# Negated row maxima of an attention kernel: turned by VectorE and DRAM rather than by TensorE, pieces 8 slots ahead

### Which function is being tuned?

```python
# x (4, 256, 512), ctx (4, 1601, 512); 32 query heads and 8 key heads of 16
q = (layernorm(x) @ Wq).reshape(4, 256, 32, 16)
k = (ctx @ Wk).reshape(4, 1601, 8, 16);  v = (ctx @ Wv).reshape(4, 1601, 8, 16)
scores = q . k * 16 ** -0.5            # each key head serves 4 query heads
out = softmax(scores) @ v @ Wo
x = x + out
x = x + experts(layernorm(x))          # 16 experts of 56, top 2
```

### Which lines change?

The transposition on TensorE and the two VectorE instructions behind it go. GpSimd splits the negated maxima (128 x 8) into a high and a low part, side by side in a 128 x 32 tile whose other 16 columns are zero. VectorE transposes this tile in squares of 32 x 32. SyncE stores the result to DRAM (16 KB), waits for the store, and loads the two parts into the rows of qs from there. The place in the order where VectorE turns the maxima is the third pair of the group behind (TURN_MAX_AT) instead of the fourth, and all pieces run 8 slots ahead instead of 6, so that 9 pairs of the second group instead of 7 are made in the projection stage. The numbering of the pieces is simpler, as the maxima take no bank any more. The tile tick is moved and widened, and GpSimd zeroes the unused columns at the start.

```diff
@@ -51,11 +51,13 @@
 SROWS = KROWS + 2
 HALF = QC // 2
 ROWS = 64
-FIRST_AHEAD = 6
+FIRST_AHEAD = 8
 PLACES = 2
 BEHIND = 2
 FIRST_PAIRS = PAIRS * FIRST_AHEAD // TILES
-EARLY = PAIRS + 1 + FIRST_PAIRS
+EARLY = PAIRS + FIRST_PAIRS
+TURN_MAX_AT = 2
+SQUARE = 32
 KB = 1024
...
@@ -537,6 +539,8 @@
     def vector(dve):
         dve.sem_inc(k.rows_free, 3)
+        for i in range(2):
+            dve.sem_inc(k.max_stored[i], 16)
         def turn(n, j):
             if n >= N_JOBS:
...
@@ -646,9 +650,10 @@
     operands(0)
     piece_max = [sb(f"piece_max{i}", [P, UNITS], F32) for i in range(2)]
+    tick = k.at("tick", [P, 3], AT_NUMBERS + 64)
     neg_max = [sb(f"neg_max{i}", [P, NQ], F32) for i in range(2)]
-    max_hi = [sb(f"max_hi{i}", [NQ, P], F32R) for i in range(2)]
-    max_lo = [sb(f"max_lo{i}", [NQ, P], F32R) for i in range(2)]
+    max_parts = [sb(f"max_parts{i}", [P, SQUARE], F32R) for i in range(2)]
+    max_rows = [sb(f"max_rows{i}", [P, SQUARE], F32R) for i in range(2)]
     operands(1)
     assert base[0] - k_base(nc) <= AT_EARLY_END
     operands(2)
...
@@ -677,7 +681,11 @@
     rows_ready = sem("rows_ready")
     rows_free = sem("rows_free")
     max_ready = sem("max_ready")
+    max_hi = sem("max_hi")
     max_split = sem("max_split")
+    max_zero = sem("max_zero")
+    max_turned = sem("max_turned")
+    max_stored = [sem(f"max_stored{i}") for i in range(2)]
     scores_ready = sem("scores_ready")
     probs_ready = sem("probs_ready")
     v_ready = sem("vg_ready")
...
@@ -716,22 +724,15 @@
         g, i = g + 1 + ahead, i + 1 + ahead
         steps = []
         for u in units(part, place):
-            if u == 3 and not (last and i > FOUR):
+            if u == TURN_MAX_AT and not (last and i > FOUR):
                 steps.append((g - 1, i - 1, "max"))
             if not (last and i >= FOUR):
                 steps.append((g, i, u))
         return steps
-    def index(g, step, last=False):
-        if step == "max":
-            return PAIRS + (PAIRS + 1) * g + (3 if not last else 0)
-        if isinstance(g, int) and g == 0:
-            return step
-        return PAIRS + (PAIRS + 1) * (g - 1) + step + (step >= 3)
-    FIRST_STEPS = ([(0, step) for step in range(PAIRS)] + [(1, step) for step in range(3)] + [(0, "max")]
-                   + [(1, step) for step in range(3, FIRST_PAIRS)])
+    def index(g, step):
+        return PAIRS * g + step
     def turn_slots(last):
...
@@ -768,10 +765,20 @@
                 nc.gpsimd.tensor_copy(vg[i % 2][0:rows, t0:t1, 0:HD],
                                       src.rearrange("p o t d -> p (o t) d")).then_inc(v_ready, 1)
-        def after():
-            nc.gpsimd.tensor_tensor(tick[:], k.eps[:], k.eps[:], ALU.add)
+        def after(n=0):
+            nc.gpsimd.tensor_tensor(tick[:, n:n + 1], k.eps[:], k.eps[:], ALU.add)
+        def split_max(g, i):
+            pool.wait_ge(max_ready, g + 1)
+            after(1)
+            hi, lo = (max_parts[i % 2][:, NQ * n:NQ * (n + 1)] for n in range(2))
+            nc.gpsimd.tensor_copy(hi, neg_max[i % 2][:]).then_inc(max_hi, 1)
+            pool.wait_ge(max_hi, g + 1)
+            after(2)
+            nc.gpsimd.tensor_tensor(lo, neg_max[i % 2][:], hi.bitcast(F32), ALU.subtract).then_inc(max_split, 1)
         def divide(h):
...
@@ -787,6 +794,14 @@
             after()
             nc.gpsimd.tensor_tensor(here[1], att[:], here[0].bitcast(F32), ALU.subtract).then_inc(att_lo, 1)
+        for i in range(2):
+            nc.gpsimd.memset(max_parts[i][:, 2 * NQ:].bitcast(F32), 0.0).then_inc(max_zero, 1)
+        pool.wait_ge(max_zero, 2)
+        split_max(0, 0)
+        pool.wait_ge(k.kq_ready, k.all_kq)
+        for i in range(2):
+            nc.gpsimd.memset(vg[i][:, :, HD:], 1.0).then_inc(vg_ones, 1)
+        pool.wait_ge(vg_ones, 2)
         pool.sem_inc(att_ready, 1)
         pool.sem_inc(att_lo, 1)
         pool.wait_ge(k.v_free, k.first_v + 1)
...
@@ -805,14 +820,18 @@
             copy(h, i + 2)
         for i in range(FOUR):
+            split_max(i + 1, i + 1)
             copy_next(0, i)
         with pool.Fori(1, TURNS - 1) as h:
             for i in range(FOUR):
+                split_max(FOUR * h + i + 1, i + 1)
                 copy_next(h, i)
                 if i == 2:
                     divide(h - 1)
-        for i in range(FOUR - 2):
-            copy_next(TURNS - 1, i)
+        for i in range(FOUR - 1):
+            split_max(GROUPS - FOUR + i + 1, i + 1)
+            if i < FOUR - 2:
+                copy_next(TURNS - 1, i)
         divide(TURNS - 2)
         divide(TURNS - 1)
...
@@ -834,12 +853,17 @@
             sp.dma_start(qs[i][at + 2 * HD:at + KROWS, :].bitcast(F32).rearrange("r (h q) -> r h q", q=S),
                          heads[:, 0, :].rearrange("(h d) q -> d h q", d=HD)).then_inc(loaded[i], 16)
-    def put_max(sp, g, i, last=False):
-        sp.wait_ge(rows_free, index(g, "max", last) + 1 + 3)
-        for n, src in enumerate((max_hi, max_lo)):
-            sp.dma_start(qs[i % FOUR][KROWS + n::ROWS, :].bitcast(F32).rearrange("a (j q) -> a j q", q=P),
-                         src[i % 2][:].bitcast(F32)).then_inc(max_loaded[i % FOUR], 16)
+    def put_max(sp, g, i, turn=0):
+        at = k.max_dram[i % 2]
+        sp.wait_ge(max_turned, g + 1)
+        sp.dma_start(at.rearrange("j (b q) -> b j q", q=SQUARE), max_rows[i % 2][:].bitcast(F32)
+                     ).then_inc(max_stored[i % 2], 16)
+        sp.wait_ge(max_stored[i % 2], 16 * (2 * turn + i // 2) + 32)
+        for n in range(2):
+            sp.dma_start(qs[i % FOUR][KROWS + n::ROWS, :].bitcast(F32),
+                         at[NQ * n:NQ * (n + 1), :].rearrange("(a j) q -> a (j q)", a=2)
+                         ).then_inc(max_loaded[i % FOUR], 16)
     def sync(sp):
         def put_pv(h, i):
...
@@ -912,15 +936,11 @@
         sp.wait_ge(inv_loaded, 32 * TURNS)
     def early_step_pe(pe, n):
-        g, step = FIRST_STEPS[n]
+        g, step = divmod(n, PAIRS)
         pe.wait_ge(rows_free, n + 3)
         rows_of_pe(pe, g, g, step, early_bank, LOADS)
     def rows_of_pe(pe, g, i, step, bank, all_loaded):
-        if step == "max":
-            pe.wait_ge(max_ready, g + 1)
-            pe.transpose(bank[0:NQ, 0, 0:P], neg_max[i % 2][:], k.ident[:]).then_inc(rows_ready, 1)
-            return
         if step == 0:
             pe.wait_ge(loaded[i % FOUR], all_loaded)
         for half in range(2):
...
@@ -930,14 +950,16 @@
                            ks[i % FOUR][rows, STARTS[piece]:STARTS[piece] + PIECE], start=True, stop=True)
         mm.then_inc(rows_ready, 1)
-    def rows_step_pe(pe, g, i, step, last=False):
-        pe.wait_ge(rows_free, index(g, step, last) + 2)
-        rows_of_pe(pe, g, i, step, row_bank[index(i, step, last) % 2],
+    def rows_step_pe(pe, g, i, step):
+        if step == "max":
+            return
+        pe.wait_ge(rows_free, index(g, step) + 2)
+        rows_of_pe(pe, g, i, step, row_bank[step % 2],
                    LOADS * (g // FOUR + 1) if isinstance(g, int) else LOADS // FOUR * (g - i % FOUR) + LOADS)
     def tensor(pe):
-        def rows_step(g, i, step, last=False):
-            rows_step_pe(pe, g, i, step, last)
+        def rows_step(g, i, step):
+            rows_step_pe(pe, g, i, step)
         def scores(h, i, t):
             if t == 0:
...
@@ -1036,49 +1058,51 @@
         nc.vector.tensor_reduce(neg_max[i % 2][:], piece_max[i % 2][:].rearrange("p (j c) -> p j c", c=PIECES),
                                 AX.X, ALU.max, negate=True).then_inc(max_ready, 1)
-    def max_parts(dve, g, i, bank):
-        nc.vector.tensor_copy(max_hi[i % 2][:], bank).then_inc(max_split, 1)
+    def turn_max(dve, g, i, turn=0):
         dve.wait_ge(max_split, g + 1)
-        nc.vector.tensor_tensor(max_lo[i % 2][:], bank, max_hi[i % 2][:].bitcast(F32), ALU.subtract).then_inc(rows_free, 1)
+        dve.wait_ge(max_stored[i % 2], 16 * (2 * turn + i // 2) + 16)
+        nc.vector.transpose(max_rows[i % 2][:].bitcast(F32), max_parts[i % 2][:].bitcast(F32)).then_inc(max_turned, 1)
     def early_step_dve(dve, n):
-        g, step = FIRST_STEPS[n]
+        g, step = divmod(n, PAIRS)
+        if n == PAIRS + TURN_MAX_AT:
+            turn_max(dve, 0, 0)
         rows_of_dve(dve, g, g, step, n, early_bank)
     def rows_of_dve(dve, g, i, step, n, bank):
         dve.wait_ge(rows_ready, n + 1)
-        if step == "max":
-            max_parts(dve, g, i, bank[0:NQ, 0, 0:P])
-            return
         both = piece_max[i % 2][:].rearrange("p (h n) -> p h n", h=2)
         nc.vector.tensor_reduce(both[:, :, step:step + 1], bank[:, :, 0:PIECE], AX.X, ALU.max).then_inc(rows_free, 1)
         if step == PAIRS - 1:
             rows_max(dve, i, n + 1)
-    def rows_step_dve(dve, g, i, step, last=False):
-        rows_of_dve(dve, g, i, step, index(g, step, last), row_bank[index(i, step, last) % 2])
+    def rows_step_dve(dve, g, i, step, turn):
+        if step == "max":
```

(23 more changed lines are left out.)

### What does the profiler show before the change?

How to read it: one execution, slowest core, us unless ns; L and a number is a source line. 1 busy time by engine, 2 the same in 40 slices (tenths; PEclk the granted TensorE clock), 3 DMA queues, 4 the chain that set the end, 5 groups by cost and what they waited for, 6 DMA issues and landing times.

```text
span 893.4 us, 20818 instructions
## 1 busy us (share of the span) xinstructions
PE 845.5 (95%) x7064; PEld 495.5 (55%) x7064; DVE 668.2 (75%) x948; ACT 563.9 (63%) x1079; POOL 82.7 (9%) x140
## 2 busy tenths in 40 slices
PE   5798979899999999999999999999999999899997
PEld 4687856544444444444444444444444368799996
DVE  2635347658999999999999999999999876443443
ACT  2445333357888888888888888888888953111111
POOL 4700010031000100100100100100100101000000
PEclk9899989969999999999999999999999999899999
DMA  7569765232321322321322322321320120000000
GB/s 258 165 201 331 176 214 163 64 108 45 81 57 48 90 56 50 90 57 49 92 58 46 92 56 47 93 57 45 95 57 20 39 101 1 1 1 23 23 24 23
DMA packets 51811, 73.68 MB, mean 82 GB/s; under 512 B 9773, under 2 KB 33325, under 8 KB 51777
## 3 DMA queue, kind: packets, MB, share of 16 engines
q1 hardware_dynamic: 44064, 58.01, 24.7%
q10 hardware_dynamic: 7713, 15.21, 5.4%
HBM read 55.76 MB, written 17.17 MB: 82 GB/s over the span
## 4 chain that ended last, share of the span: by engine, by line
PE 70%; DVE 14%; issue 8%; ACT 3%; DMA 2%; SPq 1%; DVEq 0%; ACTq 0%; POOL 0%; POOLq 0%
PE psum L100 25%; PE psum L963 18%; PE psum L929 12%; DVE piece_max L1055 11%; PE psum L951 11%; PE psum L360 2%; ACT pv L1013 1%; DMA tok<-in_x_dram 1%; DVE tokTlo L548 1%; PE psum L373 1%; ACT probs L1005 1%; DVE outlo L567 1%; DMA q_parts<-outlo 1%; ACT tokThi L464 1%; DMA tok<-in_ctx_dram 0%
## 5 line engine op out<-in xcount | busy, mean ns | idle before, releaser
L1055 DVE TENSOR_REDUCE piece_max<-psum 128x2 f32<-128x804 f32 x512 | 486.5, 992 | 36.8 <-PE psum L929 35.2
L1005 ACT ACTIVATE probs<-psum 128x512 f32<-128x512 f32 (+1 forms) x832 | 451.2, 596 | 80.6 <-PE psum L951 59.6
L963 PE MATMUL psum<-probs,vg 128*32 128x256 f32 (+1 forms) x3328 | 269.1, 395 | 4.2 <-ACT pv L1013 3.4
L929 PE MATMUL psum<-ks,qs 48*128 48x402 f32 x1024 | 208.4, 402 | 10.3 <-DVE piece_max L1055 7.8
L951 PE MATMUL psum<-qs,ks 50*128 50x512 f32 (+1 forms) x832 | 190.6, 440 | 0.3 <-ACT probs L1005 0.3
L929 PEld LDWEIGHTS psum<-ks,qs 48*128 48x128 f32 x1024 | 97.3, 186 | 114.2 <-issue 58.8
L963 PEld LDWEIGHTS psum<-probs,vg 128*32 128x32 f32 (+1 forms) x3328 | 66.8, 108 | 121.5 <-ACT probs L1005 92.2
L951 PEld LDWEIGHTS psum<-qs,ks 50*128 50x128 f32 (+1 forms) x832 | 91.8, 182 | 74.7 <-ACT probs L1005 70.1
L548 DVE TENSOR_TENSOR tokTlo<-psum,tokThi 128x512 fp32r<-128x512 f32 (+1 forms) x60 | 39.9, 671 | 56.7 <-ACT tokThi L464 56.6
L1439 ACT ACTIVATE tanh<-psum 128x256 f32<-128x256 f32 x28 | 10.6, 384 | 98.1 <-PE psum L1410 98.1
L464 ACT ACTIVATE tokThi<-psum 128x512 fp32r<-128x512 f32 (+1 forms) x60 | 34.6, 585 | 52.2 <-PE psum L360 52.1
(11 more groups left out here) (139 smaller groups left out, 729.7 us busy)
## 6 DMA issues: line engine op xcount, KB each, us to landing
ks<-k_parts SPq DMA_DIRECT2D x64, 200.1 KB, 3.7
tok<-in_ctx_dram ACTq DMA_DIRECT2D x11, 1024.0 KB, 5.7
ks<-k_parts SPq DMA_DIRECT2D x64, 100.1 KB, 3.6
qs<-q_parts SPq DMA_DIRECT2D x64, 64.0 KB, 3.1
raw_pv<-pv SPq DMA_DIRECT2D x32, 128.0 KB, 2.4
k_parts<-outhi SPq DMA_DIRECT2D x12, 256.0 KB, 2.9
k_parts<-outlo SPq DMA_DIRECT2D x12, 256.0 KB, 3.3
tok<-in_x_dram ACTq DMA_DIRECT2D x2, 1024.0 KB, 5.4
```

Source lines behind the costliest of these rows:

```text
L929: mm = pe.matmul(bank[:, half, 0:PIECE], qs[i % FOUR][rows, P * j:P * (j + 1)], ks[i % FOUR][rows, STARTS[piece]:STARTS[piece] + PIECE], s ...
L963: mm = pe.matmul(pv_bank[32 * j:32 * (j + 1), :], vg[i % 2][0:keys(t), t, :], probs[s % FOUR][0:keys(t), S * j:S * (j + 1)], start=t == 0, ...
L1005: nc.scalar.activation(probs[s % FOUR][0:keys(t), HALF * half:HALF * (half + 1)], score_bank[n % HALVES % 3][0:keys(t), :], ACT.Exp, scale ...
L1055: nc.vector.tensor_reduce(both[:, :, step:step + 1], bank[:, :, 0:PIECE], AX.X, ALU.max).then_inc(rows_free, 1)
```

### What were the times without the change?

| what | value |
|---|---|
| median of 3 runs | 899.38 us (893.91, 899.38, 911.84) |
| profiled execution, its own time | 895.14 us |
| its span | 893.4 us |
| mean granted TensorE clock | 0.979 |
| PE busy, whole span | 845.5 us (95%) |
| VectorE busy, whole span | 668.2 us (75%) |
| ScalarE busy, whole span | 563.9 us (63%) |
| GpSimd busy, whole span | 82.7 us (9%) |
| from 400 to 500 us: PE, VectorE, ScalarE, GpSimd busy | 98.05, 94.77, 85.70, 6.33 us, clock 1.00 |
| first and last negated maxima (L1036) | at 165.3 and 701.7 us |

### Did it help?

Run time went up by 0.65%.

The kernel after takes 897.53 us (median of 20 runs), the kernel before 892.82 us (median of 20 runs, taken beside it). The ratio is 1.0065, with a 95% interval of 1.0036 to 1.0093: slower by 0.65%, about 6 us, where 1.5% less was forecast. The profiled execution of after took 896.88 us, its span is 895.2 us, the mean granted clock 0.969 against 0.979 before. Executions over 1.5% above the fastest of their kernel, with a low granted clock (of the kernel before four in 20, 905.8 to 911.8 us), are left out of every ratio but not of the medians printed, so the two can differ.

What follows compares the result with a forecast made beforehand. The prediction took TensorE to bound the attention loop (98 of 100 us busy); 31 groups x 0.46 us saved 14 us, early pairs counted zero, giving 886 us, 1.5% less, between 875 and 898.

Steps and rivals of the forecast that it cites:

- Splitting moves to GpSimd, mostly idle: In the attention loop, splitting the maxima goes to GpSimd, taken as mostly idle; no cost was counted for it.
- The saving in the loop: In the attention loop, dropping the maxima's transposition saves 0.46 us of TensorE's order a group; about 31 groups, 14 us.
- VectorE's share: Per loop group, a square transposition of 0.2 to 0.3 us replaces two instructions; VectorE ends about 0.3 us lower, staying second.
- The longer way over DRAM: Maxima's store, wait and two loads take about 6.5 to 7 us, starting 8 us ahead of the scores; it fits.
- The strongest way to slower: In the loop, transfers over 3.5 us each make each group's scores wait 1 us: 31 us added, giving 916 us.
- The extra early pairs: FIRST_AHEAD of 8 moves two more pairs, about 1 us each, from the loop into the projection stage; counted as zero.

Runs made afterwards that it cites:

- a second trace: The kernel after, unchanged, timed and profiled again beside the kernel before: 896.76 us (8 runs), ratio 1.0066, profiled execution 897.98 us.
- the second timing: Repeat timing of the kernel after with GpSimd's split put before the wo work and FIRST_AHEAD 7 instead of 8: 881.22 us, 0.9884 of the kernel before.

### Why was the prediction wrong?

**The main cause.** The change gives GpSimd, which had no part in the maxima, one step in each group's chain, and in its fixed order the split of the second group's maxima stands behind the wait for the output weights wo and their split. VectorE waits 7.2 us for it (7.0 us in a second trace), TensorE stands still 4.3 us (4.1 us), and runs at half clock to 220 us (227 us) where it was back at full clock at 204 us before. With this split put ahead of the wo work, and nothing else changed, the kernel takes 885.48 us, 0.9933 of the kernel before instead of 1.0065: 12 us, and more than the whole loss. Even then half clock lasts to 211 us, so the order does not account for all of it. That 897.53 us lies inside the range forecast, 875 to 898 us, is luck: the forecast started from a median of three runs of 899.38 us, and beside the kernel after the same kernel takes 892.82 us. The Trainium skill states in "PSUM — Partial Sum Buffer", section "Engine vs sequencer instructions", that the queues of ScalarE, VectorE and GpSimd are strict FIFO; the traces agree: the maxima lay ready for 10.2 us (200.4 to 210.65) and were split only behind wo. In "GPSIMD Engine Reference", section "3.1 Elementwise — side-by-side cycle accounting", it gives 4497 ns for a tensor_tensor of 2048 float32 a partition; the trace has 4.51 us for just that size.

**What the low clock cost.** The mean granted clock of every execution is on record, and in the loop, from 230 to 700 us, it is 1.00 in each trace but one, so what is missing lies elsewhere. The time an execution takes, times what its mean clock lacks to 1.00, is an estimate of the full-speed time that low clock took. In the middle of the executions that the ratios use it is 12 us for the kernel before (0.986), 28 us for the kernel after (0.969), and 21 us with the split put first (0.976). So the change gained about 11 us in the loop and paid about 15 us more in low clock, besides TensorE's stop of 4 us, part of which overlaps with it; and of the 12 us that GpSimd's order is worth, about 7 are low clock by this estimate, and the rest is about the size of the stop.

**The step that failed: "Splitting moves to GpSimd, mostly idle".** The forecast took GpSimd to be free for the split, from its busy share, 6 of 100 us in the middle of the loop. That is right in the loop, where no wait for the split shows, and wrong in the first group, where GpSimd has 6.4 us of work in one block and stands 11 us before it waiting for a transfer: the split that should cost nothing came 10.2 us late, and mending its place was worth 12 us. The rows for this were in the trace of the kernel before, where GpSimd works on wo from 198 to 204.5 us, outside the window that was read. The text ahead of the forecast lets the loop begin at about 230 us; the first scores in that trace are at 184.5 us.

**The saving in the loop was right in kind, and its size a little too large.** The transposition on TensorE, put at 0.46 us a group, was worth 0.373 us (29 groups in 473.46 instead of 484.29 us). Three of four groups take 16.2 us instead of 16.6; the one with the loop's jump gains 0.24 us only. That makes 10.8 us of the 14 that were summed. The 1.25 us behind the thirtieth group are no sure part of it: in the second trace of the same kernel this stretch takes 198.81 us, as before (198.79). VectorE's share was right: the square transposition takes 0.20 us, forecast at 0.2 to 0.3. The Trainium skill states in "VectorE: DVE Perf Modes", section "The three transpose paths", that VectorE transposes blocks of 32 x 32 only; this is what the layout of the store to DRAM makes up for here, and the trace shows its price to be none on TensorE.

**The longer way over DRAM fits, as forecast.** From the start of the transposition to the issue of the loads it takes 2.2 us, and the scores that need the rows start 7.0 us after it. No scores waited for it in the loop, with 8 slots ahead nor with 7. The strongest way to slower that was named, 1 us lost per group on these transfers, did not come.

**The extra early pairs were not free.** They were counted as zero. In the kernel before, 7 slots ahead instead of 6 (one more early pair, and every piece one slot earlier) and nothing else gives 898.12 us, 1.0059 of it, about 5 us. The mean clock falls with it from 0.986 to 0.979, by the estimate above 6 us, as much as the loss; the one execution in the ratio with 0.986 took 892.25 us. In the changed kernel with GpSimd's order mended, 8 slots instead of 7 give 0.9933 instead of 0.9884, a difference that the two intervals do not quite set apart; the traces show half clock behind the projection stage until 211 us with 8 and until 198 or 202 us with 7, and the estimate of low clock is 21 us with 8 and 15 us with 7 (0.9825, the second timing). With the split first and 7 slots ahead the kernel takes 881.22 us, 1.2% less than before; that this is near the 1.5% forecast does not bear the forecast out, as it is another kernel, with GpSimd's order changed and one early pair less. So running the pieces further ahead is a second, smaller cause, shown for the kernel before and only likely for the changed one; no run tells the early pair from the earlier slots of the later pieces. Why a pair of about 1 us should bring so much low clock, and where in the kernel before it does, stays open: the only trace of it with 7 slots is of an execution of 916.6 us.

**Also open.** The projection stage ended at 189.6, 185.3 and 186.1 us in the traces of kernels with GpSimd's old order, and at 183.9, 184.4 and 183.4 us with the new one, although the edit lies behind it. The granted clock from 150 to 160 us is 0.83 in all three with the old order and 1.00 in all three with the new one, and 1.00 before; but one of those with the new order has the same 0.83 from 170 to 180 us. Three traces of each do not tell whether this is chance. So the 12 us of the order are shown as a whole by the times, while the traces place only 4 to 9 of them behind the projection stage: 34.57 or 36.01 us from there to the first finished group against 30.27, and in one of them 3.0 us more in the loop. That the stop of TensorE is what brings the additional low clock is likely from the traces, and no run shows it apart from the rest of the order's effect.

### What carries over to other kernels?

Before a step moves to an engine that looks idle, walk through that engine's whole order, start and end included, and ask at each place what it may be standing at when the new step becomes ready; an average busy share says nothing of it. A wait at the start of a stage, where the clock is low, can go with a loss larger than its length: here the order that made TensorE stop for 4 us cost 12, about 7 of them in low clock. So set the mean granted clock of all executions beside their times, and not only that of one trace. Check a steady-state saving by marks of the same work in both traces: they show at once in which stretch it was given back.

### What did the runs show of the hardware?

TensorE ran at half clock while it was busy without a gap. In the kernel before it was busy 8.5 of 10 us from 180 to 190 us, then the granted clock was 0.50 from 190 to 200 us with 10.00 of 10 us busy. Behind the stop of the kernel after it stayed at 0.50 from 215 to 220 us with 5.00 of 5 us busy; in a second trace the clock had risen to 0.69 on average during the stop (205 to 210 us), and was 0.50 from 210 to 225 us at full work. The Trainium skill, in "TensorE: Matmul & The Clock Gate", section "What's actually happening", states that throttled is the default state and that activity releases the throttle; here the fall came with work under way, and full work went on for 10 us and more without release. The measurement decides: after the start of the attention stage half clock lasts 11 us in the fastest of these kernels, 17 us before and 27 us after, and what sets that length these runs do not tell.
